# Moving one unit of shared work ahead of attention, issuing the paddings from the counts, and adding the second choice's rows by the loading DMA

## What was changed

`AHEAD` goes from 3 to 4, so that three units stand ahead of attention. `assign` and `assign_rows` are cut into `count_tiles` and five small functions, which VectorE does between other work, the last ones in the first two attention steps. The sync engine issues the twelve paddings, and TensorE begins attention, on a new semaphore `r_counted`, given with the counts; the expert weights still wait for `r_start`. At the end, GpSimd's additions and TensorE's identity products are gone. Sequences 2, 3 and 0 are loaded as before, 512 KB each. For 4, 1, 5, 6 and 7 the sync engine loads the first choice's half (256 KB), and GpSimd then issues a DMA that loads the second choice's half and adds it to the first in SBUF; VectorE makes one addition (`add_both`) in place of two. The last unit's `shared_down` goes to two banks and signals after each half, and the last sequence is added and stored in halves. Some routing steps change their order (`ranks(2)`, `weights(1)`, `weights(2)`, `a_low(4)`).

```diff
-AHEAD = 3
+AHEAD = 4
-LEAN_AT = {5: 1, 11: 2, 16: 3, 22: 4}
+LEAN_AT = {5: 1, 16: 3, 22: 4}
-POOL_SUMS = (0, 1)
-PE_SUM = 7
-LOADS = (2, 3, 0, 4, 1, 5, 7, 6)
+LOADS = (2, 3, 0)
+ADDING_LOADS = (4, 1, 5, 6, 7)
...
@@ sync engine
-            sp.wait_ge(r_start, 1)
+            sp.wait_ge(r_counted, 1)
             for e in range(E):
                 rows = ds(sp.value_load(pad_at[0:1, e:e + 1], ...), SLOTS)
                 sp.dma_start(slot_x[rows, :], pads[e * SLOTS:(e + 1) * SLOTS, :]).then_inc(padded, 16)
+            sp.wait_ge(r_start, 1)
             for j in range(WEIGHT_RING):
                 load_weights(j)
...
             for b in LOADS:
                 sp.dma_start(y_in_sb[b], result_tiled[:, :, b * TPB:(b + 1) * TPB, :]).then_inc(y_in[b], 16)
+            for b in ADDING_LOADS:
+                sp.dma_start(y_in_sb[b][:, 0, :, :], result_tiled[:, 0, b * TPB:(b + 1) * TPB, :]).then_inc(y_in[b], 16)
             for b in STORES:
-                if b in SUMMED:
-                    sp.wait_ge(x_add, SUMMED[b])
-                else:
-                    sp.wait_ge(f_pool, TOP * (POOL_SUMS.index(b) + 1))
+                sp.wait_ge(x_add, SUMMED[b])
                 sp.dma_start(batch(out_tiled, b), batch(x_all, b)).then_inc(stored, 16)
+            for n in range(2):
+                sp.wait_ge(x_add, HALF_SUMMED[n])
+                sp.dma_start(half(batch(out_tiled, BATCH - 1), n), half(batch(x_all, BATCH - 1), n)).then_inc(stored, 16)
@@ GpSimd, after the scatters
-            for n, b in enumerate(POOL_SUMS):
-                add_experts(n, b)
+            for b in ADDING_LOADS:
+                pool.wait_ge(y_in[b], 16)
+                nc.gpsimd.dma_start(y_in_sb[b][:, 0, :, :], result_tiled[:, 1, b * TPB:(b + 1) * TPB, :],
+                                    accum_op=ALU.add).then_inc(y_both[b], 16)
@@ VectorE, ahead of attention (the loop now runs over three units)
                 if b == 0:
-                    assign()
-                elif b == 1:
-                    assign_rows()
+                    count_tiles()
+                    ended_regions()
             scores_diag(0, 6)
+            owners()
             add_shared(AHEAD - 2)
             scores_diag(1, 0)
@@ VectorE, in the attention steps
                 states_out(b, PAIRS[b % 3][0])
+                if b == 0:
+                    ended_tiles()
+                elif b == 1:
+                    starts()
...
                     scores_diag(b + 2, PAIRS[(b + 2) % 3][0])
+                    if b == 0:
+                        begins()
@@ VectorE, at the end
             add_choice(2, 0)
-            shared_product(AHEAD, 1)
+            shared_product(4, 1)
             add_choice(2, 1)
-            for b in range(AHEAD + 1, BATCH):
-                shared_product(b, 0)
-                shared_product(b, 1)
-                if b < BATCH - 1:
-                    add_choice(b - 1, 0)
-                    add_choice(b - 1, 1)
-                add_shared(b - 1)
-            add_choice(6, 0)
-            add_choice(6, 1)
-            add_shared(7)
+            shared_product(5, 0)
+            add_choice(3, 0)
+            shared_product(5, 1)
+            add_shared(4)
+            add_choice(3, 1)
+            add_choice(0, 0)
+            shared_product(6, 0)
+            add_choice(0, 1)
+            shared_product(6, 1)
+            add_both(4)
+            add_shared(5)
+            add_both(1)
+            shared_product(7, 0)
+            add_both(5)
+            shared_product(7, 1)
+            add_shared(6)
+            add_both(6)
+            add_both(7)
+            add_last(0)
+            add_last(1)
@@ TensorE
-            pe.wait_ge(r_start, 1)
+            pe.wait_ge(r_counted, 2)
             diag(0, 6)
...
-                if b == PE_SUM:
-                    pe.wait_ge(y_in[b], 16)
-                    for k in range(TOP):
-                        mm(down_bank(b)[:, :], ident, y_in_sb[b][:, k, :, :].rearrange("p t d -> p (t d)"), start=(k == 0), stop=False)
-                    pe.wait_ge(d_act, CS * (b + 1))
                 for t in range(TPB):
+                    to = last_bank(2 * t // TPB) if b == BATCH - 1 else down_bank(b)
...
+                    if b == BATCH - 1 and t == TPB // 2 - 1:
+                        last.then_inc(d_y, 1)
```

More of the change, by code:

```diff
@@ L81 @@
 EARLIER = AHEAD + 2 * BATCH
-SUMMED = {2: EARLIER + 2, 3: EARLIER + 5, 4: EARLIER + 8, 5: EARLIER + 11, 6: EARLIER + 14, 7: EARLIER + 15}
-DOWN_FREE = {5: EARLIER + 5, 6: EARLIER + 8, 7: EARLIER + 11}
-POOL_SUMS = (0, 1)
-PE_SUM = 7
-LOADS = (2, 3, 0, 4, 1, 5, 7, 6)
-STORES = (2, 3, 4, 0, 5, 1, 6, 7)
+SUMMED = {2: EARLIER + 2, 3: EARLIER + 5, 0: EARLIER + 7, 4: EARLIER + 8, 1: EARLIER + 10, 5: EARLIER + 11, 6: EARLIER + 13}
+HALF_SUMMED = (EARLIER + 15, EARLIER + 16)
+DOWN_FREE = {6: EARLIER + 4, 7: EARLIER + 9}
+LOADS = (2, 3, 0)
+ADDING_LOADS = (4, 1, 5, 6, 7)
+STORES = (2, 3, 0, 4, 1, 5, 6)
 C_ID = 0
@@ L229, in block_kernel @@
         b_h, b_gelu, b_o, b_evac, b_v = sems("b_h", "b_gelu", "b_o", "b_evac", "b_v")
-        r_step, r_root, r_cum, r_rank, r_pos, r_slot, r_start, r_gap, r_lean, r_weight = sems(
-            "r_step", "r_root", "r_cum", "r_rank", "r_pos", "r_slot", "r_start", "r_gap", "r_lean", "r_weight")
+        r_step, r_root, r_cum, r_rank, r_counted, r_pos, r_slot, r_start, r_gap, r_lean, r_weight = sems(
+            "r_step", "r_root", "r_cum", "r_rank", "r_counted", "r_pos", "r_slot", "r_start", "r_gap", "r_lean", "r_weight")
         pushed = [sem(f"pushed{g}") for g in range(len(GROUPS))]
@@ L242, in block_kernel, with half @@
         e_up, e_gate, e_act, e_y, e_bias, e_yev = sems("e_up", "e_gate", "e_act", "e_y", "e_bias", "e_yev")
-        f_pool, stored = sems("f_pool", "stored")
+        stored = sem("stored")
         y_in = [sem(f"y_in{b}") for b in range(BATCH)]
+        y_both = {b: sem(f"y_both{b}") for b in ADDING_LOADS}
         def batch(ap, b):
             return ap[:, b * TPB:(b + 1) * TPB, :]
+        def half(ap, n):
+            return ap[:, n * TPB // 2:(n + 1) * TPB // 2, :]
         def tiles_of(g):
@@ L270, in down_bank, with last_bank @@
             return bank[3 - max(0, b - AHEAD) % 2]
+        def last_bank(n):
+            return (down_bank(BATCH - 1), bank[1])[n]
         def over_tiles(ap):
@@ L361, in _ @@
                 sp.dma_start(y_in_sb[b], result_tiled[:, :, b * TPB:(b + 1) * TPB, :]).then_inc(y_in[b], 16)
+            for b in ADDING_LOADS:
+                sp.dma_start(y_in_sb[b][:, 0, :, :], result_tiled[:, 0, b * TPB:(b + 1) * TPB, :]).then_inc(y_in[b], 16)
             for b in STORES:
-                if b in SUMMED:
-                    sp.wait_ge(x_add, SUMMED[b])
-                else:
-                    sp.wait_ge(f_pool, TOP * (POOL_SUMS.index(b) + 1))
+                sp.wait_ge(x_add, SUMMED[b])
                 sp.dma_start(batch(out_tiled, b), batch(x_all, b)).then_inc(stored, 16)
+            for n in range(2):
+                sp.wait_ge(x_add, HALF_SUMMED[n])
+                sp.dma_start(half(batch(out_tiled, BATCH - 1), n), half(batch(x_all, BATCH - 1), n)).then_inc(stored, 16)
             for j in range(EXPERT_TILES - ROW_RING, EXPERT_TILES):
                 sp.wait_ge(e_s[j % ROW_RING], rows_landed(j))
-            sp.wait_ge(stored, 16 * BATCH)
+            sp.wait_ge(stored, 16 * (BATCH + 1))
         @block.gpsimd
@@ L425, in _ @@
                     c_root_of(MOMENTS_AT[j + 1])
-            def add_experts(n, b):
-                pool.wait_ge(x_add, EARLIER)
+            for b in ADDING_LOADS:
                 pool.wait_ge(y_in[b], 16)
-                for k in range(TOP):
-                    if k:
-                        pool.wait_ge(f_pool, TOP * n + k)
-                    nc.gpsimd.tensor_tensor(batch(x_all, b), batch(x_all, b), y_in_sb[b][:, k, :, :], ALU.add).then_inc(f_pool, 1)
-            for n, b in enumerate(POOL_SUMS):
-                add_experts(n, b)
+                nc.gpsimd.dma_start(y_in_sb[b][:, 0, :, :], result_tiled[:, 1, b * TPB:(b + 1) * TPB, :],
+                                    accum_op=ALU.add).then_inc(y_both[b], 16)
         @block.scalar
@@ L494, in _ @@
                     gelu(m + 1)
+                if m == 10:
+                    lean_of(2)
                 if n == 1 and m + 2 < ITEMS:
@@ L791, in choose, with choose_and_root @@
                 carried(g)
-            def choose_and_root(g, other):
+            def choose_and_root(g, other, between=None):
                 logits_out(g)
@@ L799, in choose_and_root @@
                 best_places(g)
+                if between is not None:
+                    a_low(between)
+                    values(between - 2)
                 root_square(other)
@@ L807, in choose_and_root, with root_end @@
                 carried(g)
+            def root_end(other):
                 root_slope(other)
@@ L829, in over_j, with count_tiles @@
```

(80 more changed lines are left out.)

## The program it belongs to

```python
xn = layernorm(x)                                  # x: (8, 512, 128)
q, k, v = mlp(xn), mlp(xn), mlp(xn)                # x @ W1 + b1, gelu, @ W2 + b2
scores = (q @ k.T / scale) * tril(ones)            # per sequence
attn = layernorm(scores @ v) * ln_w + ln_b
ys = geglu(xn @ Ws1 + bs1) @ Ws2 + bs2             # shared part, 256 hidden
logits = (xn @ Wr + br) / 1.5
top_val, top_idx = top_k(logits, 2); top_w = softmax(top_val)
yE = geglu(xn @ We1[e] + be1[e]) @ We2[e] + be2[e] # routed part, 384 hidden
out = x + attn + ys + sum over the 2 chosen experts of top_w * yE
```

## The kernel as it stood

| | before |
|---|---|
| time, median of 3 | 299.78 us |
| time of the profiled execution | 298.63 us |
| its span in the trace | 296.8 us |
| PE (TensorE) busy | 284.9 us, 96% |
| DVE (VectorE) busy | 236.9 us, 80% |
| ACT (ScalarE) busy | 203.1 us, 68% |
| POOL (GpSimd) busy | 167.1 us, 56% |
| mean granted TensorE clock | 0.994 |
| chain that ended last | PE 82%, DVE 13%, issue 1%, DMA 1% |

### Its profile

How to read it: one execution, slowest core, us unless ns; L and a number is a source line. 1 busy time by engine, 2 the same in 40 slices (tenths; PEclk the granted TensorE clock), 3 DMA queues, 4 the chain that set the end, 5 groups by cost and what they waited for, 6 DMA issues and landing times.

```text
span 296.8 us, 7007 instructions
## 1 busy us (share of the span) xinstructions
PE 284.9 (96%) x2215; PEld 266.0 (90%) x2215; DVE 236.9 (80%) x702; ACT 203.1 (68%) x447; POOL 167.1 (56%) x170
## 2 busy tenths in 40 slices
PE   8899799994999999999999999999999999999995
PEld 8677578674999999999999999999999999998993
DVE  4999974877366759898989898989898989865973
ACT  3697578650123447899999999999999988865230
POOL 3357747777777604587555555555555555566800
PEclk9999999999899999999999999999999999999999
DMA  6924734111558821587777887888777777739642
GB/s 201 304 85 141 208 147 128 54 50 56 164 145 256 322 73 40 193 264 251 263 249 244 238 260 246 268 244 263 242 247 258 258 252 256 248 104 390 241 141 71
DMA packets 40532, 59.85 MB, mean 202 GB/s; under 512 B 5360, under 2 KB 24432, under 8 KB 40272
## 3 DMA queue, kind: packets, MB, share of 16 engines
q1 hardware_dynamic: 35696, 49.44, 53.8%
q0 software_dynamic: 4800, 9.97, 9.4%
HBM read 45.24 MB, written 15.17 MB: 203 GB/s over the span
## 4 chain that ended last, share of the span: by engine, by line
PE 82%; DVE 13%; issue 1%; DMA 1%; ACT 1%; POOL 0%; DVEq 0%; POOLq 0%
PE bank L1333 20%; PE bank L1105 12%; PE bank L1106 12%; PE bank L1107 12%; PE bank L1254 4%; PE bank L1308 3%; PE bank L1263 3%; PE bank L1286 3%; PE bank L1177 2%; DVE stats L645 2%; PE bank L1288 2%; PE bank L1277 2%; PE bank L1180 2%; DVE xT_lo L705 1%; DVE wide L662 1%
## 5 line engine op out<-in xcount | busy, mean ns | idle before, releaser
L404 POOL DMA_INDIRECT result<-h_sb,wide x86 | 85.8, 997 | 66.6 <-ACT h_sb L566 52.3
L1105 PE MATMUL bank<-parts_hi,xT_hi 128*128 128x256 f32 x258 | 83.0, 322 | 0.2 <-DVE parts_lo L1021 0.2
L1333 PE MATMUL bank<-down,wide 128*128 128x128 f32 x516 | 78.4, 275 | 0.0
L398 POOL DMA_INDIRECT slot_x<-wide,slot x64 | 62.9, 984 | 25.2 <-issue 17.7
L560 ACT ACTIVATE gate_sb<-bank,down 128x256 f32<-128x256 f32 x129 | 61.1, 474 | 19.2 <-PE bank L1107 18.5
L1107 PE MATMUL bank<-parts_hi,xT_lo 128*128 128x256 f32 x258 | 72.8, 282 | 0.0
L1106 PE MATMUL bank<-parts_lo,xT_hi 128*128 128x256 f32 x258 | 72.6, 281 | 0.0
L1333 PEld LDWEIGHTS bank<-down,wide 128*128 128x128 f32 x516 | 68.2, 191 | 0.3 <-DVE wide L1027 0.2
L1027 DVE SCALAR_TENSOR_TENSOR wide<-bank,down,gate_sb 128x256 f32<-128x256 f32 x129 | 61.7, 478 | 3.5 <-ACT gate_sb L560 1.8
L1105 PEld LDWEIGHTS bank<-parts_hi,xT_hi 128*128 128x128 f32 x258 | 49.2, 191 | 0.6 <-DVE parts_lo L1021 0.6
L1106 PEld LDWEIGHTS bank<-parts_lo,xT_hi 128*128 128x128 f32 x258 | 49.1, 190 | 0.0
(11 more groups left out here) (133 smaller groups left out, 501.6 us busy)
## 6 DMA issues: line engine op xcount, KB each, us to landing
up<-in_expert SPq DMA_DIRECT2D x43, 384.0 KB, 3.3
down<-in_expert SPq DMA_DIRECT2D x43, 259.0 KB, 4.0
wide<-slot_x SPq DMA_DIRECT2D x43, 132.0 KB, 3.1
kT_all<-result SPq DMA_DIRECT2D x4, 512.0 KB, 5.6
v_all<-result SPq DMA_DIRECT2D x4, 512.0 KB, 10.0
out<-x_all SPq DMA_DIRECT2D x8, 256.0 KB, 2.4
slot_x<-in_pads SPq DMA_DIRECT2D x12, 132.0 KB
x_all<-in_x SPq DMA_DIRECT2D x3, 512.0 KB, 6.4
```

Of the source, the lines that this page charges most:

```text
L398: nc.gpsimd.indirect_dma_start(slot_x, bass.IndirectOffsetOnAxis(ap=slot[:, k, t:t + 1], axis=0), wide[k][:, t, :], None).then_inc(pushed[ ...
L404: nc.gpsimd.indirect_dma_start(result, bass.IndirectOffsetOnAxis(ap=xs_sb[j % ROW_RING][:, s, D:D + 1].bitcast(u32), axis=0), ys_sb[:, j % ...
L1105: mm(dst, w_high, x_high, start=True, stop=False)
L1333: last = mm(bank[u][:, s * D:(s + 1) * D], eact[:, u, c, s * P:(s + 1) * P], e2_sb[j % WEIGHT_RING][:, W_DOWN + c * D:W_DOWN + (c + 1) * D ...
```

## Timing with the edit

Change in run time: -2.7%.

| | before | after |
|---|---|---|
| time, median of 4 | 300.03 us (298.6 to 300.62) | 291.52 us (291.03 to 292.31) |
| ratio, with 95% interval | | 0.9726 (0.9683 to 0.9769) |
| time of the profiled execution | 298.63 us | 291.03 us |
| its span | 296.8 us | 288.9 us |
| mean granted clock in it | 0.994 | 1.0 |

A forecast was written before the change was run, and what follows sets the result against it. TensorE, busy 96% of the span, was taken as the bound: its end at 287.8 us, VectorE's at 288.8, span about 291.4, 5.4 us less. So 299.78 - 5.4 = 294.4 us, with stalls 294.7 us, between 292.8 and 297.0 us.

The forecast's parts named there:

- a small allowance: Added for stalls between VectorE and TensorE: a few tenths, taking 294.4 us to 294.7 us.
- One unit of 4.52 us leaves the tail, and the identity products' 1.72 us with it: End of the kernel: TensorE's chain loses one shared unit, 4.52 us, and sequence 7's identity products, 1.72 us.
- The gap holds 3.8 us of the unit, so attention begins 0.7 us later: Ahead of the first attention product: the moved unit fills TensorE's 3.8 us wait for tile owners; attention starts 0.7 us later.
- The sum began at the gap and let all before it stand: TensorE's end was summed as 293.35 - 4.52 - 1.72 + 0.7 = 287.8 us, with TensorE standing still once, ahead of attention.
- The owner steps fit into VectorE's idle time in the first two attention steps: Attention: owner steps moved there fit VectorE's idle time, so attention and expert tiles keep their pace; no cost.
- The accumulating loads are no brake: Tail: last load there at 285 us, wanted about 287; if processed one after another, about 307 us; slower by over 0.5%: 0.05.
- VectorE ends 1.0 us behind TensorE, and the last store takes a little under 2.8 us: End: VectorE's last half addition at 288.8 us, then a half-size final store, giving a span of about 291.4 us.
- What the span loses, the median loses: The span's saving of 5.4 us was taken off the time: 299.78 - 5.4 = 294.4 us.

## Afterwards

### Why the direction was right and the size was not

The forecast was 294.7 us (5.4 us less and a small allowance), faster; measured were 291.52 us against 300.03 us. The direction was right, and so was the move of the unit. Two savings had no term in the sum, and one cost was put at nothing.

**The main cause of the outcome is that a unit of shared work stands where TensorE waited for VectorE.** In the traces this takes 4.5 us off the end, puts attention 0.5 us later against the shared part's start, and gives back the 1.7 us that TensorE lost at half clock behind the 3.8 us wait: 5.7 us. The order of the routing steps gives 2.0 us (the five traces with the new order start the shared part at 58.90 to 59.50 us, the kernel before at 61.01) and the end of the identity products 1.7 us. The owner steps (VectorE working out which expert each tile belongs to), now in attention, take 0.6 us back, and VectorE's last addition and the store behind TensorE's end 0.9 us. Together that is the 7.9 us by which the traced spans differ. No run moved the unit alone. But the kernel before with only the new order of the routing steps took 297.32 us, and a kernel that has this order, the unit moved and the change's whole end (adding loads, no identity products), but releases attention and the paddings as before, took 290.47 us. That is 6.85 us less, where the traces give 5.7 + 1.7 - 0.9 = 6.5 us for the unit and the end.

Point by point:

- *One unit of 4.52 us leaves the tail, and the identity products' 1.72 us with it.* Right. From the end of the expert tiles to TensorE's end the traces show 22.98 us before and 16.73 us after, 6.25 us less.
- *The gap holds 3.8 us of the unit, so attention begins 0.7 us later.* The step was 0.5 us: right. But the sum took the wait for its length alone. **This is one term that failed.** After the wait the granted clock was 0.56 for 3.6 us, against 1.00 in the kernel after, and the same products took 4.74 us instead of 3.01, 1.7 us. With the wait filled by products of zeros in the kernel before, the clock stayed at 1.00 and the same stretch took 3.11 us. From 74 to 76 us the granted clock before was 0.50, which is the lower of TensorE's two levels. The Trainium skill, "TensorE: Matmul & The Clock Gate", section "Part 1: The HAM clock gate", gives 1.2 GHz for an idle or cold TensorE and 2.4 GHz for a busy, warm one; the trace agrees. The wait's own row carried a sign of it: the eight attention products behind the wait took 1.69 us, and the same eight at 77.09 us, with the clock back, 1.06 us.
- *The sum began at the gap and let all before it stand.* **This is the larger failure: the order of the routing steps had no term.** The prediction said that TensorE stands still once. The kernel before had a second wait, of 1.6 us in the projections, for the low part of the fifth sequence, which VectorE did behind a long chain of small steps. The change does it in the middle of that chain, and the shared part began 1.96 us earlier than before. With this one move undone in the kernel after (and the end of the root put back ahead of the places), the kernel took 295.08 us, 3.6 us more: 1.5 us of wait and about 2 us at a granted clock of 0.76 to 0.81. With the new order alone in the kernel before, the median fell by 3.2 us and the traced span by 1.2 us.
- *The owner steps fit into VectorE's idle time in the first two attention steps.* **This cost was put at nothing.** From the second attention product to the first transposition of expert rows the kernel after takes 0.6 us longer than the kernel before, with a 0.4 us wait for a sum that VectorE made too late. With the steps put back ahead of attention, and paddings and TensorE released by the finished owners, this stretch was as short as before and the kernel took 290.47 us, 1.05 us less. So the early issue of the paddings and the release on the counts bring nothing here: the owners are known at 69.6 us, and TensorE comes out of the third unit at 70.8 us.
- *Attention can move as early as TensorE allows.* The prediction did not ask this. With only two units ahead and the release on the counts, the 3.8 us wait was gone too and attention began at 66.3 us, but TensorE waited 1.9 us for the first expert rows, and the kernel took 293.39 us, 1.9 us more than the kernel after. GpSimd's pushes of the token rows to the experts' regions are a second chain, whose last push began at 101.95 us before and at 97.99 us after.
- *The accumulating loads are no brake.* Right. They were issued from 272.2 us, earlier than the 275.5 us assumed, and landed in 6.2 to 7.7 us rather than 4; VectorE waited 0.2 us for one. Without them, with five more additions on VectorE, the kernel took 293.71 us, 2.2 us more.
- *VectorE ends 1.0 us behind TensorE, and the last store takes a little under 2.8 us.* It was 1.4 us and 3.0 us (285.94 to 288.9), 0.7 us more than forecast together.
- *What the span loses, the median loses.* Off by 0.6 us. The forecast took a saving read from the traced execution, one of the quickest of the kernel before, off the median of all. The traced spans differ by 7.9 us and the medians by 8.5 us. Most executions of before have a lower mean clock than the traced one (0.981 to 0.989 against 0.994).

TensorE ended at 284.55 us where 287.8 us were forecast. Four differences ahead of the tail make this up: the routing order 1.96 us, the clock 1.73 us, attention put back 0.17 us less than forecast, and the owner steps 0.62 us the other way: 1.96 + 1.73 + 0.17 - 0.62 = 3.24 us.

What stays open: how the clock lost in the executions before that were not traced is shared between the two waits. Filling the second one gave 1.7 us in the medians but 0.3 us between the two traces, where the first expert rows then came 0.65 us too late.

### What to carry to other kernels

Price a wait of TensorE by its length and by the granted clock of the microseconds behind it; here that made 3.8 us into 5.5 us, and 1.5 us into 3.6 us. When a diff also reorders small steps far from the place it is about, look up the waits there too, and then ask which second chain (here GpSimd's pushes) allows the work behind to come earlier. A part of a change that prepares for a wait which another part fills should be tried alone: here it cost about 1 us.

### What the runs showed of the hardware

A wait of about 1.5 us in a stretch of small products can cost the clock, and need not. In the kernel before the clock was 1.00 behind a 1.6 us wait. In the kernel after with one move undone it was 0.76 and 0.81 behind one of 1.47 us. Behind a wait of 1.9 us for rows it was 0.57 in the traced execution, and two of four executions of that kernel had mean clocks of 0.999 and 1.0.

Products of zeros on fp16 operands, 64 of 128 columns in 3.7 us, held the full clock for the real products behind them.

A 256 KB load that adds into SBUF, issued by GpSimd, took 6.2 to 7.7 us (medians) to land, beside 7.1 us of the plain ones issued ahead of it. The stores under way with them took 5.5 us; they took 2.4 us before. The page of after (count, KB each, median us to landing):

```profile
out<-x_all SPq DMA_DIRECT2D x7, 256.0 KB, 5.5
```

and the answer on its last stretch, from 255 us:

```profile
v_all<-result SPq DMA_DIRECT2D x4, 256.0 KB, 7.1
v_all<-result POOLq DMA_DIRECT2D x4, 256.0 KB, 7.7
kT_all<-result POOLq DMA_DIRECT2D x1, 256.0 KB, 6.2
```

While the adding loads were under way, the DMA engines were busy all the time but moved little. The first row is of the kernel after, the second of the one with plain loads in their place (the last two columns are the DMA share and GB/s):

```profile
274.00:276.00 2.00, 2.00 (x10) 1.65 (x9) 2.00 (x4) 0.87 (x2) 2.00 (x4) 1.00 0.99 146
```

```profile
270.00:272.00 2.00, 2.00 (x11) 1.65 (x10) 1.98 (x4) 1.05 (x2) 1.39 (x3) 1.00 1.05 406
```

In the kernel with plain loads the stores took 2.3 us, but most of them came when those loads had landed. The Trainium skill, "DMA: Bandwidth & Descriptors", section "Issuing engines are not separate DMA queues", says that transfers of the sync, scalar and GpSimd engines run on the same 16 DMA engines and interleave; the longer stores agree with it. How much of the low rate is the adding loads' own and how much that of the stores and scatters beside them is not shown.
